# An audio tower on eight cores: the query-key set-up in two parts, constant rows behind the first scale, three banks for the first projections, keys' copies on a second queue

### Which function is being tuned?

```python
def reference(x, mel_filters, dct, w_proj, b_proj, wq, bq, wk, bk, wv, bv, wo, b2, W1, b1, W2, gelu_lut):
    frames = x[:, idx] * window                       # (64, 250, 100)
    fft = rfft(frames); power = fft.real ** 2 + fft.imag ** 2
    log_energies = log(einsum('bnf,mf->bnm', power, mel_filters) + 1e-06)
    h = einsum('bnm,km->bnk', log_energies, dct) @ w_proj + b_proj      # (64, 250, 192)

    n = layernorm(h)
    q, k, v = split_heads(n @ wq.T + bq), split_heads(n @ wk.T + bk), split_heads(n @ wv.T + bv)
    logits = where(causal, einsum('bhtd,bhsd->bhts', q, k) / 4, min)
    h = h + merge(einsum('bhts,bhsd->bhtd', softmax(logits), v)) @ wo.T

    c = clip(round(layernorm(h) / 0.02), -128, 127)
    g_in = clip(round((c @ W1.T + b1) * M1) - 10, -128, 127)
    return h + ((gelu_lut[g_in + 128] + 120) @ W2.T) * (0.01 * 0.01) + b2
```

### What does the change do?

- The set-up on TensorE is split: the matmuls for queries and keys come first and no longer wait for the value weights and the bias; those follow in a second step (`mel_v_setup`). VectorE's copies are split alike, and `mel_qkv_ready` now counts to 2.
- VectorE casts the constant rows of the keys (`keys_minus_one`, six casts) partly behind the scale of row 0: two ahead of it instead of six.
- The three projections of row 0 go to three banks (`front_ps` and the two of `score_ps`), so the second and third don't wait until ScalarE has emptied the one bank.
- Of the groups 0 and 1 (row 0) the keys' copies are issued by ScalarE's queue, the queries' still by SyncE's.
- All lists of steps are laid out anew; of the filler matmuls 29 are in the lists instead of 31.

```diff
+ACT_COPIES_OF = (0, 1)
-PE_QKV = 6
-PE_TURN = (8, 27, 40, 62, ...
-PE_PROJECT = (11, 15, 18, 31, 34, 36, 43, ...
-PE_VALUES = (22, 23, 37, 38, 50, ...
-PE_SCORES = (41, 42, 44, 45, 47, ...
+PE_QKV = 5
+PE_MEL_V = 7
+PE_TURN = (9, 28, 42, 66, ...
+PE_PROJECT = (12, 13, 15, 31, 34, 36, 48, ...
+PE_VALUES = (19, 20, 38, 39, 60, ...
+PE_SCORES = (40, 41, 44, 45, 46, ...
-FILL_AT = (1, 1, 4, 4, 5, 30, 37, 37, 37, 37, 37, 37, 41, 41, 41, 41, 43, 45, 50, 50, 65, 397, 397, 397,
-    397, 398, 398, 399, 404, 407, 407)
+FILL_AT = (1, 1, 1, 4, 4, 20, 20, 31, 35, 40, 40, 40, 45, 46, 47, 53, 53, 53, 74, 398, 398, 398, 398,
+    399, 399, 400, 405, 408, 408)
-ACT_PART0 = (7, 10, 13, 24, 27, 29, 33, ...
+ACT_PART0 = (7, 8, 10, 23, 26, 28, 33, ...
-DVE_KEYS = (4, 5, 6, 7, 9, 10)
-DVE_QKV = 11
-DVE_STATS = (8, 16, 18, 20, ...
-DVE_NORM = (12, 21, 31, 47, ...
+DVE_KEYS = (4, 5, 10, 11, 12, 15)
+DVE_QKV = 7
+DVE_MEL_V = 8
+DVE_STATS = (6, 17, 20, 21, ...
+DVE_NORM = (9, 22, 34, 48, ...
+ACT_COPIES = (26, 27)
...
+        def projected(r, g):
+            if r == 0 and g:
+                return score_ps[:, g - 1, 0:NT]
+            return front_ps[:, 0:NT]
...
-                for side, dst in enumerate((queries[p], keys[p])):
+                for side, dst in enumerate((queries[p],) if G in ACT_COPIES_OF else (queries[p], keys[p])):
...
-                pe.wait_ge(wqk_in, 32)
-                pe.wait_ge(wv_in, 16)
+                pe.wait_ge(wqk_in, 16)
                 pe.wait_ge(mel_out_ready, 1)
                 pe.wait_ge(mel_turned_ready, 1)
                 for c in range(2):
-                    mm(back_ps[0:MELS + 1, 0, 0:GROUPS * 128], mel_turned[:, c, :],
...
+                    last = mm(back_ps[0:MELS + 1, 0, 0:GROUPS * 128], mel_turned[:, c, :],
...
+                last.then_inc(mel_qkv_done, 1)
+
+            def mel_v_setup():
+
+                pe.wait_ge(wv_in, 16)
                 for c in range(2):
                     mm(back_ps[0:MELS + 1, 1, 0:D], mel_turned[:, c, :], wv[:, c, :],
                        start=(c == 0), stop=(c == 1))
                 pe.wait_ge(turner_ready, 1)
+                pe.wait_ge(bias_in, 16)
                 mm(back_ps[:, 1, 2 * D:2 * D + GROUPS], turner[:], bqk_in[:],
                    start=True, stop=True).then_inc(mel_qkv_done, 1)
...
                 if g == 0:
                     pe.wait_ge(x1_mel_ready, r + 1)
-                else:
+                elif r:
                     pe.wait_ge(whole_ready, r * GROUPS + g)
-                mm(front_ps[:, 0:NT], mel_qk[:, g, :], x1_mel[:],
+                mm(projected(r, g), mel_qk[:, g, :], x1_mel[:],
                    start=True, stop=True).then_inc(project_done, 1)
...
-                nc.scalar.activation(whole[G % 2][:], front_ps[:, 0:NT], ACT.Identity,
+                nc.scalar.activation(whole[G % 2][:], projected(r, g), ACT.Identity,
                                      bias=bqk[:, g:g + 1]).then_inc(whole_ready, 1)
...
+            def bring_keys(G):
+
+                act.wait_ge(parts_out[0], ROW_STORES)
+                heads = slice(G * GROUP, (G + 1) * GROUP)
+                for first, count, at in COPIES[1]:
+                    kept = parts_kept[0][1, first:first + count].rearrange(
+                        "s (d h) n -> (s d) (h n)", h=GROUP)
+                    act.dma_start(
+                        keys[0][at * HD:(at + count) * HD, heads, :].rearrange("p h n -> p (h n)"),
+                        kept[:, heads.start * NT:heads.stop * NT]).then_inc(copies_in[0][G], 16)
...
             for t in range(ACT_END):
+                for G in due(ACT_COPIES, t):
+                    bring_keys(G)
...
-                                  "p (a h d) -> p a d h", d=HD, h=GROUP))
+                                  "p (a h d) -> p a d h", d=HD, h=GROUP)).then_inc(mel_qkv_ready, 1)
+
+            def mel_v_keep():
+
+                dve.wait_ge(mel_qkv_done, 2)
                 v.tensor_copy(bqk[:], back_ps[:, 1, 2 * D:2 * D + GROUPS])
```

More of the change, by code:

```diff
@@ L57 @@
 ACT_CHUNKS = (2, 3, 5)
-PE_SPECTRUM = (0, 5, 7, 10, 14, 19, 24, 26)
-PE_MEL = (3, 9, 13, 17, 20, 28, 30, 33)
-PE_EMBED = (4, 16, 21, 25, 29, 32, 35, 39)
+PE_SPECTRUM = (0, 6, 8, 11, 14, 21, 25, 27)
+PE_MEL = (3, 10, 18, 22, 24, 29, 33, 35)
+PE_EMBED = (4, 17, 23, 26, 30, 32, 37, 43)
 PE_MEL_OUT = 1
 PE_MEL_TURN = 2
-PE_QKV = 6
[L66 to L70, removed]
@@ L71 @@
-PE_VALUES = (22, 23, 37, 38, 50, 52, 84, 86, 123, 128, 163, 178, 213, 216, 261, 271)
-PE_SCORES = (41, 42, 44, 45, 47, 48, 53, 54, 60, 61, 67, 68, 72, 73, 75, 78, 79, 83, 85, 89, 90, 93,
[4 rows of a table removed]
-PE_SHIFT = (51, 63, 76, 91, 103, 116, 129, 144, 164, 177, 191, 205, 221, 234, 250, 267, 281, 296,
-    307, 321, 336, 350, 362, 377)
-PE_LOGITS = (55, 56, 58, 59, 65, 66, 69, 71, 81, 82, 87, 88, 95, 96, 99, 100, 106, 107, 111, 113,
[4 rows of a table removed]
-PE_MIX = (64, 77, 92, 105, 118, 131, 148, 160, 180, 210, 219, 224, 256, 272, 280, 299, 310, 316,
-    340, 344, 351, 378, 382, 387)
@@ L86 @@
[L86 to L93, removed]
@@ L94 @@
-PE_LAST_CODES = (398, 402)
-PE_LAST_FFN1 = (399, 403, 404, 405)
-PE_END = 408
-FILL_FIRST = 8
-FILL_AT = (1, 1, 4, 4, 5, 30, 37, 37, 37, 37, 37, 37, 41, 41, 41, 41, 43, 45, 50, 50, 65, 397, 397, 397,
-    397, 398, 398, 399, 404, 407, 407)
[L101 to L105, removed]
-    140, 143, 145)
@@ L107 @@
[L107 to L110, removed]
[1 row of a table removed]
+PE_QKV = 5
+PE_MEL_V = 7
+PE_BASE = 69
+PE_MASK = 16
+PE_TURN = (9, 28, 42, 66, 104, 142, 197, 241)
+PE_PROJECT = (12, 13, 15, 31, 34, 36, 48, 52, 55, 70, 73, 77, 106, 111, 117, 147, 153, 160, 201,
+    206, 210, 245, 249, 256)
@@ new lines @@
+PE_VALUES = (19, 20, 38, 39, 60, 61, 83, 84, 124, 126, 166, 167, 215, 218, 263, 273)
+PE_SCORES = (40, 41, 44, 45, 46, 47, 49, 51, 56, 57, 64, 65, 75, 76, 78, 80, 82, 86, 88, 91, 92, 94,
[4 rows of a table added]
+PE_SHIFT = (50, 62, 74, 90, 99, 112, 131, 145, 165, 180, 192, 208, 223, 236, 252, 269, 283, 295,
+    308, 322, 337, 351, 363, 377)
+PE_LOGITS = (53, 54, 58, 59, 67, 68, 71, 72, 79, 81, 85, 87, 95, 96, 100, 101, 107, 108, 113, 114,
[4 rows of a table added]
+PE_MIX = (63, 89, 93, 118, 130, 135, 162, 178, 182, 212, 221, 226, 258, 274, 281, 300, 311, 317,
+    341, 345, 352, 379, 383, 388)
@@ new lines @@
+PE_BACK = (97, 102, 138, 144, 186, 191, 230, 238, 285, 290, 320, 325, 358, 364, 390, 391)
+PE_TURN2 = (105, 150, 196, 251, 298, 331, 371)
+PE_OUT = (109, 110, 172, 173, 204, 205, 267, 268, 303, 304, 335, 336, 375, 376, 395, 396)
+PE_CODES = (129, 189, 244, 292, 334, 367, 389)
+PE_FFN1 = (134, 148, 156, 195, 207, 222, 254, 272, 276, 297, 307, 312, 340, 348, 353, 374, 378, 382,
+    392, 397, 398)
+PE_FFN2 = (169, 170, 235, 237, 284, 286, 324, 326, 359, 362, 386, 387, 401, 402, 407, 408)
+PE_LAST_TURN = (393, 394)
@@ new lines @@
+PE_LAST_CODES = (399, 403)
+PE_LAST_FFN1 = (400, 404, 405, 406)
+PE_END = 409
+FILL_FIRST = 8
+FILL_AT = (1, 1, 1, 4, 4, 20, 20, 31, 35, 40, 40, 40, 45, 46, 47, 53, 53, 53, 74, 398, 398, 398, 398,
+    399, 399, 400, 405, 408, 408)
+ACT_TABLES = 29
+ACT_POWER = (0, 3, 4, 6, 11, 15, 18, 20)
+ACT_LOG = (1, 5, 12, 14, 17, 21, 25, 27)
+ACT_HID = (2, 9, 16, 19, 22, 24, 31, 32)
+ACT_PART0 = (7, 8, 10, 23, 26, 28, 33, 35, 38, 46, 48, 51, 66, 69, 74, 88, 92, 95, 116, 119, 121,
+    140, 143, 145)
+ACT_VALUES = (13, 30, 41, 59, 82, 107, 131, 160)
@@ L112 @@
+ACT_SHIFT = (34, 42, 49, 57, 62, 70, 80, 87, 98, 105, 112, 120, 129, 137, 144, 152, 161, 167, 175,
+    183, 189, 197, 204, 210)
+ACT_EXP = (36, 37, 39, 40, 44, 45, 47, 50, 52, 53, 54, 55, 60, 61, 63, 64, 67, 68, 71, 73, 75, 76,
[1 row of a table added]
     118, 123, 124, 126, 127, 132, 133, 135, 136, 138, 139, 141, 142, 147, 148, 150, 151, 155, 156,
[2 rows of a table removed]
-ACT_RAW = (43, 51, 58, 66, 74, 81, 89, 97, 106, 122, 128, 130, 146, 154, 160, 169, 176, 180, 190,
[2 rows of a table added]
+ACT_RAW = (43, 56, 58, 72, 79, 81, 96, 103, 106, 122, 128, 130, 146, 154, 159, 169, 176, 180, 190,
@@ L116 @@
     193, 198, 212, 216, 219)
-ACT_MIXED = (72, 98, 115, 149, 168, 186, 207)
-ACT_SIGNS1 = (96, 125, 153, 174, 196, 210, 222)
-ACT_SIGNS2 = (100, 134, 158, 177, 199, 213, 223)
+ACT_MIXED = (65, 99, 113, 149, 168, 186, 207)
+ACT_SIGNS1 = (89, 125, 153, 174, 196, 211, 222)
+ACT_SIGNS2 = (97, 134, 158, 177, 199, 215, 223)
 ACT_LAST_MIXED = (220, 221)
@@ L124 @@
 DVE_CENTRE = 0
-DVE_OWN = 2
-DVE_LATER = 13
-DVE_KEYS = (4, 5, 6, 7, 9, 10)
+DVE_OWN = 3
+DVE_LATER = 14
+DVE_KEYS = (4, 5, 10, 11, 12, 15)
 DVE_MEL_OUT = 1
-DVE_MEL_TURNED = 3
-DVE_QKV = 11
[L131 to L136, removed]
[4 rows of a table removed]
-DVE_JOIN = (37, 43, 50, 55, 60, 67, 73, 83, 91, 96, 106, 116, 123, 130, 140, 146, 151, 160, 170,
-    177, 186, 196, 203, 212)
@@ L143 @@
[L143 to L157, removed]
+DVE_MEL_TURNED = 2
+DVE_QKV = 7
+DVE_MEL_V = 8
+DVE_LOOKUP = (19, 23, 25, 27, 28, 29, 40, 46)
+DVE_BASE = 51
+DVE_STATS = (6, 17, 20, 21, 24, 26, 42, 43)
+DVE_PARTS = (13, 16, 18)
```

(57 more changed lines are left out.)

### What does the profiler show before the change?

How to read it: one execution, slowest core, us unless ns; L and a number is a source line. 1 busy time by engine, 2 the same in 40 slices (tenths; PEclk the granted TensorE clock), 3 DMA queues, 4 the chain that set the end, 5 groups by cost and what they waited for, 6 DMA issues and landing times.

```text
span 172.2 us, 4909 instructions; the slowest of 8 cores (171.1 to 172.2 us)
## 1 busy us (share of the span) xinstructions
PE 162.8 (95%) x1524; PEld 127.5 (74%) x1524; DVE 130.5 (76%) x629; ACT 120.4 (70%) x262; POOL 83.7 (49%) x231
## 2 busy tenths in 40 slices
PE   7989999899799999999999999999999999999981
PEld 3548875567577887789888798979869879966570
DVE  6695989997678459787977889689699787746760
ACT  2227878476788988797788879797697687692340
POOL 5140389884484776386428737744142143222420
PEclk9999999999999999999999999999999999999999
DMA  4948543768759639637873736674330100101012
GB/s 81 235 112 238 126 95 97 192 161 172 188 124 175 177 94 197 174 87 168 195 191 93 160 121 160 155 174 127 102 89 0 48 2 7 44 4 45 0 36 61
DMA packets 16050, 20.26 MB, mean 118 GB/s; under 512 B 3615, under 2 KB 15703, under 8 KB 16023
## 3 DMA queue, kind: packets, MB, share of 16 engines
q1 hardware_dynamic: 15357, 19.43, 46.1%
q10 hardware_dynamic: 666, 0.50, 1.5%
HBM read 12.24 MB, written 7.68 MB: 116 GB/s over the span
## 4 chain that ended last, share of the span: by engine, by line
PE 61%; DVE 15%; DMA 9%; SPq 5%; issue 4%; ACT 2%; POOL 2%; DVEq 0%; ACTq 0%
PE back_ps L895 6%; DMA parts_kept<-parts 6%; PE logits_ps L815 6%; PE score_ps L777 5%; PE mix_ps L846 5%; PE logits_ps L817 4%; PE mix_ps L844 4%; PE back_ps L943 4%; PE back_ps L926 4%; PE front_ps L757 4%; SPq L597 4%; DVE masked L1580 4%; DMA keys<-parts_kept 3%; PE mix_ps L860 2%; PE score_ps L1010 2%
## 5 line engine op out<-in xcount | busy, mean ns | idle before, releaser
L1580 DVE CUSTOM_DVE_ANT_0 masked<-score_ps,later 125x125 bf16<-125x125 f32 x192 | 56.7, 349 | 8.7 <-PE score_ps L779 8.0
L1176 ACT ACTIVATE probs<-logits_ps 125x375 f32<-125x375 f32 x96 | 41.6, 484 | 9.9 <-PE logits_ps L819 9.8
L815 PE MATMUL logits_ps<-later_keys_t,ident_b 125*125 125x250 bf16 x96 | 27.4, 285 | 0.6 <-ACT queries L1165 0.6
L1165 ACT COPY queries<-logits_ps 12x1000 bf16<-12x1000 bf16 x24 | 23.6, 984 | 5.7 <-PE logits_ps L795 5.0
L817 PE MATMUL logits_ps<-queries,keys 108*125 108x250 bf16 x96 | 26.1, 272 | 0.0
L777 PE MATMUL score_ps<-keys,queries 96*125 96x250 bf16 x96 | 24.2, 280 | 1.1 <-DMA keys<-parts_kept 0.9
L819 PE MATMUL logits_ps<-queries,keys 108*125 108x125 bf16 x96 | 20.9, 218 | 0.0
L779 PE MATMUL score_ps<-keys,queries 96*125 96x125 bf16 x96 | 19.7, 218 | 0.0
L815 PEld LDWEIGHTS logits_ps<-later_keys_t,ident_b 125*125 125x125 bf16 x96 | 12.9, 135 | 6.9 <-ACT queries L1165 2.9
L1305 POOL TENSOR_TENSOR left<-whole,parts 128x250 f32<-128x250 f32 x21 | 13.6, 648 | 8.5 <-ACT parts L1151 8.5
L777 PEld LDWEIGHTS score_ps<-keys,queries 96*125 96x125 bf16 x96 | 12.9, 134 | 5.6 <-DVE peak L1580 3.4
(11 more groups left out here) (189 smaller groups left out, 371.2 us busy)
## 6 DMA issues: line engine op xcount, KB each, us to landing
parts_kept<-parts SPq DMA_DIRECT2D x32, 187.5 KB, 4.2
queries<-parts_kept SPq DMA_DIRECT2D x48, 93.8 KB, 2.8
keys<-parts_kept SPq DMA_DIRECT2D x24, 125.0 KB, 2.9
keys<-parts_kept SPq DMA_DIRECT2D x24, 62.5 KB, 3.1
out<-result SPq DMA_DIRECT2D x7, 168.0 KB
w_i<-in_w_t SPq DMA_DIRECT2D x2, 576.0 KB, 8.8
frames<-in_frames SPq DMA_DIRECT2D x8, 93.8 KB, 4.4
wqk<-in_wqk ACTq DMA_DIRECT2D x1, 288.0 KB, 4.9
```

The costliest lines, as they stand in the source:

```text
L815: mm(bank[:, 0:NT], ident_b[0:TB, 0:TB], later_keys_t[:], start=True, stop=False, skip_group_check=True)
L1165: nc.scalar.copy(queries[r % 2][rows, g * GROUP:(g + 1) * GROUP, :].rearrange("p h (b n) -> p h b n", n=TB), turned[:, :, 0:TB].unsqueeze( ...
L1176: nc.scalar.activation(probs[G % 2][:, j, :], logits_ps[0:TB, m % 2, 0:TRI], ACT.Exp, scale=HD ** -0.5).then_inc(exp_done, 1)
L1580: last = v.tensor_tensor_reduce(masked[n % 2][:, keys_of], score_ps[0:TB, n % 2, keys_of], later[:, TB - b * TB:2 * TB], 1.0, MASKED, ALU. ...
```

### How long did it take before?

| | before |
|---|---|
| time, median of 3 runs | 174.02 us (173.62 to 178.93) |
| the profiled execution's own time | 174.02 us |
| its span, slowest core (core 0) | 172.2 us; all cores 171.1 to 172.2 |
| granted TensorE clock of the cores | 0.996 to 1.000 |
| busy: TensorE, VectorE, ScalarE, GpSimd | 162.8, 130.5, 120.4, 83.7 us |
| TensorE busy from 60 to 100 us | 39.76 us |
| TensorE busy from 100 to 140 us | 40.00 us |
| longest wait of TensorE for keys from 23 to 62 us | 0.9 us |

### What was predicted before the run?

TensorE was taken to bound the kernel behind the front (busy 39.8 of 40 us). Gains of about 0.6, 0.8 to 1.2 and 0.8 us made about 2.5 us to the first score; 2.0 carried: 172.0 us, range 170.3 to 173.9.

### What happened to the run time?

The edit cost 2.4% of the run time.

The changed kernel takes 178.73 us (median of 10 runs, 177.26 to 180.65); the kernel before took 175.59 us in the same session. The ratio is 1.024, with a 95% interval of 1.018 to 1.030: slower, where 1% faster was forecast. Some executions of every kernel here are a few per cent longer, on one half of the chip; the medians count them, the ratios leave them out.

The account below looks back on a forecast made before the run.

Parts of the forecast that it names:

- three links of the chain to the first score: Chain to row 0's first score: fewer casts ahead, projections in three banks, keys issued by ScalarE; together about 2.5 us sooner.
- The first projection comes 0.6 us sooner, the three follow each other.: Row 0's front: two casts ahead bring the first projection about 0.6 us sooner; three banks take 0.8 to 1.2 us off.
- So the last parts and their store begin 1.5 to 1.9 us sooner: Row 0, behind the projections: last parts and the store, whose landing takes 6.01 us, begin some 1.5 to 1.9 us sooner.
- ScalarE's issuing brings the first scores 0.8 us sooner.: Row 0's copies back: ScalarE issues keys beside SyncE's queries, so the first keys start 0.8 us sooner, another 0.8 us gained.
- the strongest way to the other side: ScalarE blocks on the store's landing before issuing keys, row 1 starts late: 174.8 us; slower by over 2%: 0.04.
- SyncE's queue gets free 2.2 us sooner, so row 1 keeps up.: Behind the first score: the copies alone free SyncE's queue 2.2 us sooner, so row 1's keys should keep up.
- Fewer fillers only make room.: TensorE, 23 to 31 us: fewer than eleven filler matmuls make room worth about 2 us, capping the gain near 2.5.
- What is gained ahead of the first score reaches the end.: Behind the front TensorE is the bound, so an earlier first score shifts that stretch's start; 2.0 us carried, some given back.

### Why was the prediction wrong?

**The main cause of the slower time is that ScalarE issues the keys' copies.** With them back on SyncE, and all else of the change kept, the time fell from 178.7 to 175.4 us (ratio to the kernel before 1.004 instead of 1.024). With this part alone put into the kernel before, the time rose from 174.15 to 176.9 us. ScalarE runs its steps in order: it issues for 1.16 and 1.07 us, is idle behind these for 0.81 and 0.72 us, and row 1's copies of the projections (`whole`) stand behind that. TensorE, in order too, has row 1's projections and values ahead of the first score and waits for those `whole` twice, 0.6 us each on a core at full clock. Some 1.6 us of it shows on core 3, which had full clock with and without:

| core 3, us behind row 0's logarithm | first score of row 0 | of row 1 | of row 2 | last logits | TensorE busy, idle up to there |
|---|---|---|---|---|---|
| before | 24.06 | 36.94 | 49.56 | 145.49 | 142.85, 2.64 |
| after | 23.16 | 39.89 | 53.56 | 147.55 | 143.17, 4.38 |
| after, keys' copies on SyncE | 21.59 | 38.31 | 51.99 | 145.98 | 142.87, 3.11 |

The last two lines differ by 1.57 us at each point: what is lost ahead of the first score is still lost at the end.

The step that failed first is the sum itself: three links of the chain to the first score (projection, store, copies back) were to bring that score 2.5 us sooner, and it came 0.2 us sooner (23.8 us behind row 0's logarithm instead of 24.0, mean of the cores). In the kernel before, the first score was not held by the end of that chain: row 0's first keys and queries had landed 0.8 to 2.5 us before it on every core. TensorE came to it late, busy for 22.68 of the 24.06 us from the logarithm on core 3, with 13 filler matmuls among it. So a shorter chain could win little, and a later `whole`, which TensorE does wait for, cost at once.

Step by step:

- *The first projection comes 0.6 us sooner, the three follow each other.* Right, and the second part was worth more than the 0.8 to 1.2 us forecast. The first came 6.14 us behind row 0's logarithm instead of 6.67 us, and from first to third it took 1.26 us instead of 2.85 (core 3).
- *So the last parts and their store begin 1.5 to 1.9 us sooner* (the terms add up to 1.4 to 1.8). Wrong. ScalarE's third copy `whole` did come 1.1 us sooner (9.17 us behind the logarithm instead of 10.24), and the first store did begin 1.1 us sooner (17.33 - 7.23 against 19.31 - 8.15 on core 3), the last one not: 12.95 against 12.76 us behind the logarithm. VectorE makes the second and third parts, and it took the 1.1 us back. The first three of the casts put behind the scale cost nothing: they end at 14.89 us, when the first part is just there. Then VectorE has the fourth cast (0.68 us), the mask `later` (0.28) and the statistics of another row (from 18.18 us) ahead of the last `left`, which starts at 18.99 us though its input was there at 17.30. In the kernel before it started 0.44 us behind its input. VectorE on core 3 of the changed kernel:

```profile
12.58 0.41 DVE L1590 TENSOR_TENSOR x_mel<-logmel,front_ps 96x250 f32<-96x250 f32 x1 [0.30 <-PE front_ps L759]
13.03 1.86 DVE L1477 CAST keys<-minus_own 12x1000 bf16<-12x1000 f32 x3
...
16.04 0.28 DVE L1454 CAST later<-back_ps 125x125 bf16<-125x125 f32 x1
16.35 0.68 DVE L1477 CAST keys<-minus_own 12x1000 bf16<-12x1000 f32 x1
...
18.18 0.61 DVE L1575 BATCH_NORM_STATS2 stats<-hid 125x6 f32<-125x192 f32 x2
...
18.99 0.39 DVE L1597 TENSOR_TENSOR left<-whole,parts 128x250 f32<-128x250 f32 x1
...
19.74 0.42 DVE L1602 TENSOR_TENSOR parts<-left,parts 128x250 bf16<-128x250 f32 x1
```

- *ScalarE's issuing brings the first scores 0.8 us sooner.* This is the step that turned the sign. It cost 1.8 us instead: the first scores came 23.8 us behind the logarithm with it and 21.9 us without it. I priced what SyncE gets rid of and not what ScalarE takes on, a term put at nothing in the sum. I named ScalarE's blocking as the strongest way to the other side, at 174.8 us, but only 4% went to slower by over 2%, and I had it block on the store's landing. In the changed kernel it never did: the store had landed 0.5 to 0.7 us before ScalarE came to issue, on every core, and it was the issuing that held it up. The Trainium skill, "DMA: Bandwidth & Descriptors", section "Rules for kernel authors", says that spreading copies over issuing engines saves only the issue time of the sequencer. The traces agree: on core 3 the keys' copies landed after a median of 3.1 us from ScalarE and 2.6 us from SyncE, so nothing but issue time was to be won. It was won on SyncE, for keys that already came early, and paid on ScalarE, for which TensorE waits.
- *SyncE's queue gets free 2.2 us sooner, so row 1 keeps up.* Wrong in effect. With ScalarE issuing, row 1's first store waits for row 1's own first parts, which ScalarE has made late: with this part alone in the kernel before it was issued at 30.69 us on core 0 (30.94 us without it), and on core 3 it was even later, 30.72 us instead of 29.71.
- *Fewer fillers only make room.* Wrong. The gap that the waits opened had none in it, and TensorE's clock fell to 1.2 GHz behind it on some cores: on core 2 it was busy for 1.98 of 4 us from 27 to 31, and the granted clock was 0.50 to 0.52 from 31 to 40 us. Six fillers put into the gap held the clock at 1.00 there on all cores and took the time from 178.7 to 177.3 us (the intervals of the two ratios, 1.024 and 1.017, overlap). As the time is that of the slowest of eight cores, one core with a low clock is enough to set it. Taking the kernel before's fillers out of the same place brought the low clock too and cost 0.7% (0.3 to 1.1%; 174.15 to 175.8 us).
- *What is gained ahead of the first score reaches the end.* This failed as well. With the copies on SyncE the first score came 2.5 us sooner on core 3 and the last logits 0.5 us later. Part of the sooner score is work moved behind it: ahead of it TensorE had five fillers, one transposition and one embedding fewer. From there to row 1's first score the new order takes 16.7 us, the old one 12.9: it is busy for 15.0 us instead of 12.4, with that transposition and embedding, one projection, one transposition of row maxima and two fillers more, and idle for 1.7 us instead of 0.5, 0.7 us of this in a filler that waits for VectorE's base row. Up to the last logits TensorE's busy time is the same (142.85 and 142.87 us) and its idle time 0.5 us longer. Copies of row 1 issued up to 3 us sooner did not move row 1's first score (38.33 against 38.31 us). That TensorE's order of steps takes the gain back is read from the traces; no run here put the old order back, so what each moved step costs is open.

The size of it all: about 1.4 us for the clock (rough), about 1.6 us for the late `whole` at full clock, and the rest of the change, which was to win 1 to 2 us, wins nothing (1.004, 0.998 to 1.009). One loss of the changed kernel is left unexplained: in the profiled execution, on cores 1, 6 and 7 TensorE waited 0.6 to 2.1 us for row 2's keys, and on no core of the kernel before (there 0.7 to 0.9 us for row 1's, on three cores).

### What carries over to other kernels?

Before a chain is shortened, look whether anyone waits at its end: data that land 1 us before the engine comes to them can come 2 us sooner and win nothing. Before an issue of a copy is moved to another engine, list what stands behind it in that engine's order, and who waits for that: each issue took some 0.6 us of ScalarE's time here, and it belongs on an engine with nothing urgent. Work put behind a critical step of the same engine is still on the chain if the chain comes back to that engine. And when a gap of TensorE moves, its fillers have to move along: a filler is worth more than its place in the list shows, unless it waits for something itself.

### What did the runs show of the hardware?

The low clock comes for a short idle time and stays longer than that: with 1.98 of 4 us busy it fell to 0.50 for the 9 us behind (core 2), and with 3.01 of 4 us busy in the kernel before without its fillers it fell to 0.50 from 31 to 35 us (core 6), behind one wait of 1.5 us. It doesn't strike all cores of one execution alike. In the changed kernel core 5 waited twice for `whole`, 0.60 and 0.66 us, and its clock was 0.59 from 31 to 35 us; core 3 waited 0.61 and 0.64 us and kept 1.00. In the kernel before without its fillers core 4 kept 1.00 behind the same wait of 1.5 us.

Two kernels in which ScalarE's issues open the gap, in pieces or as a whole, are far apart: two waits of 0.6 us each (1.5 and 0.5 us on the slowest core) with ScalarE's issues early gave 178.7 us, one wait of 2.64 us with the issues late gave 181.3 us and a low clock on all eight cores.
